# An expert layer on both row halves of TensorE, activations behind the exponentials, and a fifth looked-up column in every other batch

**Profiler page.** How to read it: one execution, slowest core, us unless ns; L and a number is a source line. 1 busy time by engine, 2 the same in 40 slices (tenths; PEclk the granted TensorE clock), 3 DMA queues, 4 the chain that set the end, 5 groups by cost and what they waited for, 6 DMA issues and landing times.

```text
span 2972.7 us, 49675 instructions
## 1 busy us (share of the span) xinstructions
PE 2129.6 (72%) x17296; PEld 1836.4 (62%) x17296; DVE 2293.1 (77%) x5796; ACT 891.9 (30%) x1556; POOL 1970.7 (66%) x1973
## 2 busy tenths in 40 slices
PE   0567765059888888888888788888888888878000
PEld 0456554048777777777777677777777677767000
DVE  9899999968777777777777777776777777777577
ACT  0355554132322322223222322223222322222132
POOL 6533330067777777777777777777777777777574
PEclk9966765579999999998899899998999899999555
DMA  3211111012222222222212222222122212221343
GB/s 82 61 25 27 27 27 38 19 48 55 52 48 50 54 46 48 51 47 52 45 48 52 52 45 48 45 52 52 45 48 52 52 45 48 51 46 42 105 118 87
DMA packets 172196, 151.38 MB, mean 51 GB/s; under 512 B 88720, under 2 KB 151104, under 8 KB 170720
## 3 DMA queue, kind: packets, MB, share of 16 engines
q1 hardware_dynamic: 93216, 109.06, 11.9%
q0 software_dynamic: 61536, 37.39, 8.5%
q10 hardware_dynamic: 17392, 4.35, 0.7%
HBM read 94.85 MB, written 55.80 MB: 51 GB/s over the span
## 4 chain that ended last, share of the span: by engine, by line
POOL 59%; issue 20%; DVE 16%; PE 3%; ACT 1%; DMA 1%; SPq 1%; POOLq 0%; DVEq 0%; ACTq 0%
POOL key_b L697 54%; DVE key_b L1078 5%; DVE key_a L1078 5%; POOL spare L718 4%; PE ps_sort L732 1%; PE ps_att L776 1%; DVE stats L1145 1%; DVE work L1068 1%; DVE key_a L1080 0%; SPq L522 0%; DVE mv L1148 0%; DVE key_b L1080 0%; DVE X L1139 0%; DVE key_b L1082 0%; ACT piece L943 0%
## 5 line engine op out<-in xcount | busy, mean ns | idle before, releaser
L697 POOL DMA_INDIRECT key_b<-node_table,src_i x1664 | 1633.0, 981 | 507.1 <-issue 507.1
L813 PE MATMUL ps_sort<-piece,work 128*128 128x256 bf16 x12288 | 1479.4, 281 | 14.7 <-DVE work L1222 14.7
L813 PEld LDWEIGHTS ps_sort<-piece,work 128*128 128x128 bf16 x12288 | 1241.1, 102 | 213.3 <-issue 31.0
L1235 DVE TENSOR_TENSOR shared<-ps_sort,low_mask 128x512 f32<-128x512 f32 x256 | 164.8, 685 | 333.9 <-PE ps_sort L813 333.8
L826 PE MATMUL ps_att<-big,w_s 128*128 (+1 forms) x512 | 192.8, 514 | 297.4 <-ACT hid L983 297.4
L972 ACT ACTIVATE ex<-expo 128x136 f32<-128x136 f32 x128 | 40.5, 316 | 1179.9 <-DVE expo L1296 1179.9
L1316 DVE TENSOR_TENSOR shared<-iota,shared 128x1024 bf16<-128x1024 bf16 x512 | 322.3, 686 | 0.0
L826 PEld LDWEIGHTS ps_att<-big,w_s 128*128 128x128 f32 x512 | 115.4, 250 | 330.2 <-ACT hid L983 315.4
L675 POOL DMA_INDIRECT shared<-vocabulary_rows,ids x128 | 151.6, 1184 | 238.3 <-DVE X L1139 186.9
L1222 DVE TENSOR_SCALAR work<-near_code 128x512 bf16<-128x512 bf16 x1024 | 230.4, 296 | 0.0
L975 ACT ACTIVATE orow<-run 128x340 f32<-128x340 f32 x128 | 128.6, 1005 | 280.6 <-DVE run L1308 280.6
(11 more groups left out here) (253 smaller groups left out, 2368.6 us busy)
## 6 DMA issues: line engine op xcount, KB each, us to landing
spare<-row_codes SPq DMA_DIRECT2D x128, 256.0 KB
key_b<-node_table,src_i POOLq DMA_INDIRECT x1664
slot_rows<-orow SPq DMA_DIRECT2D x128, 204.0 KB, 1.9
expert_rows<-y_out SPq DMA_DIRECT2D x64, 256.0 KB
big<-expert_rows SPq DMA_DIRECT2D x8, 2048.0 KB, 7.8
vocabulary_rows<-big SPq DMA_DIRECT2D x4, 1088.0 KB
result<-shared ACTq DMA_DIRECT2D x8, 512.0 KB, 5.7
shared<-vocabulary_rows,ids POOLq DMA_INDIRECT x128, 2.6
```

The lines of the kernel that those rows point to most:

```text
L697: pool.indirect_dma_start(grow[:, i % GROW, c, :], None, table, bass.IndirectOffsetOnAxis(ap=gidx[:, i * CH + c:i * CH + c + 1], axis=0)). ...
L813: m = pe.matmul(ps_own[s][:, c, :], onehot[:, s, l, c * P:(c + 1) * P], piece[:, k, l, :, :].rearrange("p f l -> p (f l)"), start=(l == 0 ...
L1235: m = V.tensor_tensor(chosen[:, c:c + 2, :, :], ps_own[s][:, c:c + 2, :].rearrange("p c (f l) -> p c f l", l=L2), low_mask[:, c:c + 2, :]. ...
```

**Old kernel.**

| | before |
|---|---|
| time, median of 3 runs | 2978.76 us (2978.06 to 2978.88) |
| profiled execution, its time | 2974.47 us |
| profiled execution, its span | 2972.7 us |
| busy, share of the span | PE 72%, PEld 62%, DVE 77%, ACT 30%, POOL 66% |
| chain that ended last | POOL 59%, issue 20%, DVE 16%, PE 3% |
| gathers of L697, first and last start | 607.7 and 2746.4 us |

**Reference program.**

```python
h = (x_flat @ W_gat).reshape(M, HEADS, NUM_EXPERTS)           # M = 16384, 4 heads of 4
e = leaky_relu(a_src[src] + a_dst[dst], negative_slope=0.2)   # src, dst: edges and self loops
ee = exp(e - segment_max(e, dst)[dst])
msg = h[src] * (ee / segment_sum(ee, dst)[dst])[:, :, None]
agg = segment_sum(msg, dst).reshape(M, 16) + b_gat
scores = _layernorm(agg, ln_gamma, ln_beta).reshape(M, 4, 4).mean(1)
topk_s, topk_i = top_k(scores, 2); w = softmax(topk_s)
for ei in range(4):
    g = where(topk_i == ei, w, 0.0).sum(-1)
    hh = gelu(x @ W1[ei] + b1[ei], approximate=False)         # 64 -> 128
    out = out + g[..., None] * (hh @ W2[ei] + b2[ei])         # 128 -> 64
```

**Patch.** The fifth column is looked up by TensorE in every batch with s = 0 (`OWNS = (5, 4)`), which then has 12 gathers in place of 13. Its sums go to the free half of the PSUM bank that also takes the first layer of one token half (`ps_fifth`). The first layer runs two experts for each pair of batches and both halves of the feature rows (two sets of 256 tokens) as separate matmuls of 64 rows each, in place of four experts with weights padded by zeros to 128 rows. ScalarE does the activations of the first of the two experts right behind the exponentials of the batch, and those of the second at the place where all four stood. TensorE's loop over the batches becomes straight-line code. VectorE's mask, product, reduction and one-hots cover five columns in batches with s = 0. Several small tiles move into `work` and `shared` to make room.

```diff
-    OWN, L1, L2 = 4, 8, 16
+    OWN, OWNS, L1, L2 = 5, (5, 4), 8, 16
...
-        w1_s = sb("w1_s", [P, 2, EX, HID])
+        w1_s = sb("w1_s", [P, EX, HID])
...
+        ps_fifth = ps_att[0][:, 2 * P:4 * P]
         ps_hid = [ps_att[m][:, 0:2 * P] for m in range(2)]
...
-                for c in range(OWN, CH):
+                for c in range(OWNS[i % 2], CH):
                     pool.indirect_dma_start(grow[:, i % GROW, c, :], None, table,
...
-                        m = pe.matmul(ps_own[s][:, c, :], onehot[:, s, l, c * P:(c + 1) * P],
+                        m = pe.matmul(ps_own[s][:, c, :] if c < 4 else ps_fifth, onehot[s][:, l, c * P:(c + 1) * P],
...
-            def hidden(j, h, e):
-                pe.wait_ge(hid_ready, j * (2 * EX) + (h * EX + e + 1))
-                pe.matmul(ps_hid[e % 2], w1_s[:, h, e, :], xn2T[:, bass.ds(j * (2 * P), 2 * P)],
-                          start=True, stop=True).then_inc(hid_mm, 1)
...
+            def first_layer(j, q, e):
+                pe.wait_ge(hid_ready, j * 8 + q * 4 + 2 * e + 2)
+                for h in range(2):
+                    half = slice(h * D, (h + 1) * D)
+                    pe.matmul(ps_hid[h], w1_s[half, 2 * q + e, :], xn2T[half, j * 2 * P:(j + 1) * 2 * P],
+                              start=True, stop=True).then_inc(hid_mm, 1)
+
+            def second_layer(j, q, h):
+                if h == 0:
+                    pe.wait_ge(y_ready, j * 2 + q + 1)
+                    pe.wait_ge(hid_ready, j * 8 + q * 4 + 6)
+                for a in range(2):
+                    for e in range(2):
+                        m = pe.matmul(ps_y[:, 2 * a + h, e * D:(e + 1) * D], hid[:, e, h, a * P:(a + 1) * P],
+                                      w2_s[:, 2 * q + e, :], start=True, stop=True)
+                if h == 1:
                     m.then_inc(y_mm, 1)
...
-                        for c in range(OWN):
+                        for c in range(OWNS[1 - s]):
                             if more:
                                 m = own_column(1 - s, c)
+                            if s == 0 and c == 0:
+                                pe.wait_ge(own_read, n + 3)
                             if s == 0 and c % 2 == 0:
-                                hidden(j, h, c)
-                                hidden(j, h, c + 1)
+                                first_layer(j, h, c // 2)
                             if s == 1 and c < 2:
-                                expert(j, h, c)
+                                second_layer(j, h, c)
...
-            with pe.Fori(0, BATCHES // 2 - 1) as j:
-                columns_of(j, False)
-            columns_of(BATCHES // 2 - 1, True)
+            for j in range(BATCHES // 2):
+                columns_of(j, j == BATCHES // 2 - 1)
...
                         act.activation(ex[:, s, :, :], expo[:, s, :, :], ACT.Exp).then_inc(exp_ready, 1)
+
+                        def activate(e):
+                            for a in range(2):
+                                act.wait_ge(hid_mm, j * 8 + (h * 4 + 2 * e + a + 1))
+                                act.activation(hid[:, e, a, :], ps_hid[a], ACT.Gelu, bias=b1_s[:, 2 * h + e:2 * h + e + 1]
+                                               ).then_inc(hid_ready, 1)
+
+                        if s == 0:
+                            act.wait_ge(y_mm, j * 2 + (h + 1))
+                            activate(0)
                         act.wait_ge(run_ready, n + 1)
...
                         if s == 0:
-                            act.wait_ge(y_mm, j * 2 + (h + 1))
-                            for e in range(EX):
-                                act.wait_ge(hid_mm, j * (2 * EX) + (h * EX + e + 1))
-                                act.activation(hid[:, e, :], ps_hid[e % 2], ACT.Gelu, bias=b1_s[:, e:e + 1]
-                                               ).then_inc(hid_ready, 1)
+                            activate(1)
```

More of the change, by code:

```diff
@@ L149, in build @@
         key_b = sb("key_b", [P, LANE])
-        work = sb("work", [P, 4096])
+        work = sb("work", [P, 4608])
         upper = work[:, 0:HALF]
@@ L159, in build @@
         top_half = work[:, 3712:3712 + P // 2]
-        onehot = work[:, :].bitcast(BF16).rearrange("p (s l e) -> p s l e", s=2, l=L1)
+        onehot = [work[:, a:b].bitcast(BF16).rearrange("p (l e) -> p l e", l=L1)
+                  for a, b in ((0, L1 * OWNS[0] * P // 2), (L1 * OWNS[0] * P // 2, L1 * (OWNS[0] + OWNS[1]) * P // 2))]
         shared = sb("shared", [P, 8192])
@@ L177, in build @@
         rest = shared[:, 4096:6144].rearrange("p (n h e) -> p n h e", h=HD, e=EX)
[L178 to L181, removed]
+        chosen = shared[:, 6144:6144 + OWN * L2 * HE].rearrange("p (c f l) -> p c f l", c=OWN, l=L2)
+        weighed = shared[:, 7424:7424 + OWN * 2 * HE].rearrange("p (c n f) -> p c n f", c=OWN, n=2)
+        code_f = shared[:, 2176:2176 + OWN * P].rearrange("p (c i) -> p c i", c=OWN)
+        code_i = shared[:, 2816:2816 + OWN * P].bitcast(I32).rearrange("p (c i) -> p c i", c=OWN)
         gated = shared[:, 0:16 * EX * D].rearrange("p (k e d) -> p k e d", k=16, e=EX)
@@ L193, in build @@
         tabt = sb("tabt", [P, 2, 4, TAB_W])
-        hist = sb("hist", [P, P])
-        incl = sb("incl", [P, P])
+        hist = work[:, 0:P]
+        incl = work[:, P:2 * P]
         rowsum = sb("rowsum", [P, 1])
         rowoff = sb("rowoff", [P, 1])
-        end = sb("end", [P, P])
+        end = work[:, 2 * P:3 * P]
         endT = sb("endT", [P, NB + 32], U32)
@@ L226, in build @@
         high_off = sb("high_off", [P, 1])
-        hid = sb("hid", [P, EX, 2 * P])
-        y_out = sb("y_out", [P, 2, EX * D])
+        hid = sb("hid", [P, 2, 2, 2 * P])
+        y_out = sb("y_out", [P, 4, 2 * D])
         lane_sum = sb("lane_sum", [P, 3, SUM_W])
-        laneT = sb("laneT", [SUM_W, 3, P])
-        lneg = sb("lneg", [SUM_W, P])
+        laneT = work[0:SUM_W, 3 * P:6 * P].rearrange("p (n l) -> p n l", n=3)
+        lneg = work[0:SUM_W, 6 * P:7 * P]
         lmax = sb("lmax", [SUM_W, P + 1])
-        lexp = sb("lexp", [SUM_W, 2, P])
+        lexp = work[0:SUM_W, 7 * P:9 * P].rearrange("p (n l) -> p n l", n=2)
         lsum = sb("lsum", [SUM_W, P + 1])
@@ L251, in build @@
         code_row = spare[:, 0:2 * OWN * P].rearrange("p (s e) -> p s e", s=2)
-        code_own = spare[:, 1024:1024 + OWN * P]
+        code_own = shared[:, 3456:3456 + OWN * P]
         trow = spare[:, 0:2 * TB * ROW_W].rearrange("p (s k f) -> p s k f", s=2, k=TB)
@@ L269, in build @@
         ps_value = ps_att[0]
-        ps_own = [ps_sort[:, m * 1024:(m + 1) * 1024].rearrange("p (c f) -> p c f", c=OWN) for m in range(2)]
+        ps_own = [ps_sort[:, m * 1024:(m + 1) * 1024].rearrange("p (c f) -> p c f", c=4) for m in range(2)]
+        ps_fifth = ps_att[0][:, 2 * P:4 * P]
         ps_hid = [ps_att[m][:, 0:2 * P] for m in range(2)]
-        ps_y = ps_norm[:, :].rearrange("p (a f) -> p a f", a=2)
+        ps_y = ps_norm[:, :].rearrange("p (t f) -> p t f", t=4)
         ps_cnt = ps_front[:, 0:P]
@@ L366, in build @@
         digits_made = sem("digits_made")
-        w1_blank = sem("w1_blank")
         hot_ready = sem("hot_ready")
@@ L505, in _ @@
             sp.dma_start(gate_p[:, 2, :], beta.broadcast_to([P, HE])).then_inc(ffn_in, 16)
-            sp.wait_ge(w1_blank, 1)
             for h in range(2):
-                sp.dma_start(w1_s[h * D:(h + 1) * D, h, :, :], w1).then_inc(ffn_in, 16)
+                sp.dma_start(w1_s[h * D:(h + 1) * D, :, :], w1).then_inc(ffn_in, 16)
             sp.wait_ge(self_made, 1)
@@ L555, in code_load @@
             def code_load(n, s):
-                sp.dma_start(code_row[:, s, :], codes[bass.ds(n, 1), :].broadcast_to([P, OWN * P])).then_inc(code_in[s], 16)
+                sp.dma_start(code_row[:, s, 0:OWNS[s] * P], codes[bass.ds(n, 1), 0:OWNS[s] * P].broadcast_to([P, OWNS[s] * P])
+                             ).then_inc(code_in[s], 16)
             for n in range(2):
@@ L563, in _ @@
             rows_v = rows[0:NSLOT, :].rearrange("(p t) f -> p t f", p=P)
-            y_v = yexp.rearrange("p (j a h) f -> p j a h f", a=2, h=2)
             def store_rows(j, final):
@@ L576, in store_rows @@
                             sp.wait_ge(y_ready, j * 2 + (h + 2))
-                            sp.dma_start(y_v[:, bass.ds(j, 1), :, h, :].rearrange("p o a f -> p (o a) f"), y_out[:, :, :]
+                            sp.dma_start(yexp[:, bass.ds(j * 4, 4), h * 2 * D:(h + 1) * 2 * D], y_out[:, :, :]
                                          ).then_inc(y_stored, 16)
@@ L597, in _ @@
             pool.memset(qw_s[:, :, :], 0.0).then_inc(query_blank, 1)
-            pool.memset(w1_s[:, :, :, :], 0.0).then_inc(w1_blank, 1)
             pool.memset(ones_f[:, :], 1.0).then_inc(ones_made, 1)
@@ L801, in _ @@
             for c in range(OWN):
-                m = pe.transpose(ps_norm[:, c * P:(c + 1) * P], code_f[:, c, :], ident_f[:, :])
```

(56 more changed lines are left out.)

**Effect.** Run time went down by 3.3%.

The changed kernel takes 2880.54 us, the median of four runs (2879.30 to 2882.61), against 2978.82 us before (2978.06 to 2979.49): a ratio of 0.967, 95% interval 0.9655 to 0.9682, or 98.3 us less. That is 22 us under the forecast of 2903 us and 11 us under the low end of its range.

What follows compares the result with a forecast made beforehand. GpSimd's gathers were taken to set the pace at 1.286 us each, with TensorE close behind at 31.4 to 32.9 us a pair. 2978.8 - 82 (64 gathers) + 6 (given back) gave about 2903 us, between 2892 and 2945.

Steps and rivals of the forecast that it cites:

- 64 fewer take 82 us off: GpSimd's gathers: one fewer in every other batch, 64 x 1.286 = 82 us, if nothing else exceeds 32.1 us for two batches.
- 6 us to be given back: Whole kernel: GpSimd keeps the lead in nearly all batches, but a few us of the 82 us are lost, entered as +6.
- 30.0 to 31.5 us for a pair of batches: TensorE's busy time: 28.6 us today, plus 2.9 us for the fifth column, less what the first layer saves.
- a remaining wait of about 1.4 us: TensorE's wait for the experts' activations, 4.6 us a pair today; the second expert could start some 3 us earlier.
- at most 1.5 us was allowed for: TensorE's first layer: running its halves side by side takes off at most half of 3.0 us a pair.
- The way to end slower: TensorE: the 4.6 us wait only moves elsewhere, 35.3 us a pair, kernel 3100 us; chance of slower overall 0.09.

**Why the prediction was wrong: every gather was priced at a fixed length.**

**What the gathers are worth.** The prediction said that GpSimd's gathers set the pace, 1.286 us each, and that 64 fewer take 82 us off. That holds: GpSimd waits for nothing but issue after the change too, and the stretch from first to last gather became 95.1 us shorter while the span became 95.2 us shorter. This is the main cause of the 98.3 us: with the new first layer and early activations but 13 gathers in every batch, the kernel took 2957.5 us; the 64 gathers make the other 77 us.

**The step that failed.** The sum ended with 6 us to be given back, 2978.8 - 82 + 6, a term worked out from no row. In its place 16 us more came (12.8 us in the two profiled executions): a gather did not keep its 1.286 us but took 1.278 us. The prediction treated the length of a gather as fixed and never asked what made its mean of 981 ns longer than the 0.94 us that most of them took in the timeline of before. VectorE does: a gather in whose middle VectorE's 0.91 us scan of the running sums begins is held until 0.16 us before the scan's end. From 800 to 2600 us this befell 61 of 108 batches before and 9 of 114 after. In the changed kernel the scan began within 0.1 us of a gather's start in 95 of the 114 batches (32 of 108 before), and those gathers averaged 0.946 us: it held none of them. What gathers lasted beyond 0.945 us fell from 47.8 to 31.9 us in this stretch: beside the scan from 22.4 to 5.0 us, beside VectorE's one-hots only from 22.0 to 20.1 us.

Two of VectorE's tasks left out of both kernels agree that VectorE makes up the missing 16 us: without the one-hots the two still differ by 91.6 us, and without the scan too by 75.6 us, under the price of 64 gathers (80.6 us). These runs do not price the scan alone, as in the changed kernel another operation of VectorE then held gathers in its place (11.7 us, where it was 2.3 us).

Why the scan now begins where it holds nothing stays open. A guess is that VectorE now waits for a gather's landing in 109 of 128 batches (52 before), since TensorE's columns are ready in time, and so starts in step with the gathers: behind such a wait the scan began harmlessly in 95 of 105 batches. But with four looked-up columns in every batch VectorE waited so in 98 of 109 batches, and the scan began harmlessly behind only 38 of these waits. Gathers were short there all the same (1.274 us), with 12.9 us held beside the scan and 16.4 us beside the one-hots.

The Trainium skill, "SBUF — State Buffer", section "Who interferes with whom", says that a VectorE instruction with two SBUF inputs contends with a GpSimd instruction that reads SBUF; by the same page's section "Summary: rules for kernel authors", the second one to issue fully blocks until the first finishes. The traces agree that the two contend: the scan has two such inputs, a gather reads its row numbers from the tile `src_i` in SBUF, and a gather in whose middle it begins ends 0.16 us before it does. They differ from the page on which one is held, and the measurement decides: a gather that had begun 0.65 us ahead of the scan became longer, 1.40 us, and the scan took its usual 0.91 us. VectorE's reduction of one input (L1241 before) held none: the 111 gathers from 800 to 2600 us that overlapped longest with it averaged 0.945 us.

**TensorE.** The prediction put its work at 30.0 to 31.5 us for a pair of batches and a remaining wait of about 1.4 us for the activations (4.6 less some 3 would leave 1.6), so that it would stand close to the pace. Measured were 29.3 us of work, 1.2 us of that wait, and 1.5 us of another, for the histogram's one-hots. That the parts add up to the pace of 32.0 us confirms none of them, as an engine that is not the pace waits out the rest. The work came out lower as the columns' matmuls took 273 ns each in place of 281, at a granted clock of 1.00 from 800 to 2600 us where it had been 0.91, and as the first layer fell by 1.6 us a pair where at most 1.5 us was allowed for. The early activations alone did not bring the wait down so far: with them but four columns in every batch, TensorE still waited 3.9 us a pair, at a granted clock of 0.92. VectorE's waits for columns fell from 273.9 to 11.8 us. So TensorE kept up, with less to spare than this looks: with the activations put back behind the copies of the running sums it waited 3.6 us a pair, VectorE waited 368.0 us for columns, and the kernel took 3014.6 us, 38 us over the time before.

**The way to end slower.** It was that TensorE's waiting would only move to another place, with 3100 us. The new wait for the histogram one-hots is such a place, but it is 1.5 us a pair and fits in the pace. TensorE's program without a loop cost no time that shows in the pace: the wait for issue at its weight loads of the columns rose from 31.0 to 57.5 us over the whole span, on an engine that is not the pace. A wait for the reader of the fifth column shows in no row.

**What to carry to other kernels.**

Price a chain of gathers by its pitch, and ask how far the mean lies above the shortest: here nearly all of the difference lay beside VectorE's scan and one-hots, and a change that moved VectorE changed it. To take work off the leading engine, first make the engine that gets it wait less: here the moved activations made the fifth column pay, and without them the same exchange lost 38 us. Where an engine has time to spare, more work on it is still not free if its operations hold the leading one: 64 more scans of 0.85 us cost 20 us, 64 of 1.30 us cost 61 us, though VectorE waited for gathers in 81 and 65 of 128 batches.

**What the runs showed of the hardware.**

A gather's issue on GpSimd took 0.94 us, with 0.30 us to the next, in all kernels, by the median; single ones lasted 1.40 us beside VectorE's 0.91 us scan of two f32 inputs, 2.15 us beside the end of an added scan and eight bf16 comparisons with a constant in a row, and 2.94 us beside four bf16 comparisons of two tensors in a row. Where the same scan began within 0.1 us of a gather's start, in 95 batches, those gathers averaged 0.946 us. After 3.54 us of waiting TensorE took 4.46 us for 24 bf16 matmuls of 256 columns, at a granted clock of 0.62; after 1.27 us it took 2.79 us, at 1.00. Two first-layer matmuls of 64 rows each, on the two halves of TensorE's rows, took 0.70 us together, where two of 128 rows took 1.03 us, both at a granted clock of 1.00.
